# A two-layer transformer with experts on one core: late queries ahead of the scores, next keys behind them, and another order of work where the latent stage begins

**Profiler page.** One profiled execution on the slowest core, in us unless ns is written; L12 is line 12 of the kernel. 1 busy time (PEld: TensorE's weight loads), 2 busy tenths in 40 slices (PEclk: granted clock), 3 DMA queues, 4 the chain that ended last, 5 costly groups with the idle time before them and its releaser, 6 DMA issues. The chain is left out here.

```text
span 2775.0 us, 61020 instructions
## 1 busy us (share of the span) xinstructions
PE 2649.2 (95%) x18023; PEld 1838.3 (66%) x18024; DVE 1515.7 (55%) x4435; ACT 1101.0 (40%) x2902; POOL 903.2 (33%) x1743
## 2 busy tenths in 40 slices
PE   8999999999999999998899988999999999999698
PEld 5777776777777767775566645665666665656597
DVE  4555555555555555555666645655556655554332
ACT  2443444334434443343366623443334433334222
POOL 2121112222211222221455526444444344440343
PEclk9999999999999999999899999999999999999799
DMA  7000000000000000002588841000010000100351
GB/s 243 4 9 7 9 9 9 9 9 3 7 7 9 9 9 9 9 4 99 173 255 254 198 127 38 26 22 22 22 39 27 22 22 22 30 18 5 99 179 26
DMA packets 87780, 145.65 MB, mean 52 GB/s; under 512 B 22418, under 2 KB 64399, under 8 KB 86176
## 3 DMA queue, kind: packets, MB, share of 16 engines
q1 hardware_dynamic: 44320, 84.85, 9.6%
q0 software_dynamic: 20848, 41.09, 5.7%
q10 hardware_dynamic: 22544, 18.89, 2.0%
HBM read 116.17 MB, written 29.51 MB: 53 GB/s over the span
## 5 line engine op out<-in xcount | busy, mean ns | idle before, releaser
L1037 PE MATMUL psG<-W,ctxT 128*125 128x512 f32 (+2 forms) x896 | 406.8, 597 | 4.8 <-DVE v L2754 4.8
L1031 PE MATMUL psG<-ctxT,W 128*128 128x375 f32 (+1 forms) x1024 | 385.6, 524 | 2.8 <-ACT ctxT L1910 1.5
L1031 PEld LDWEIGHTS psG<-ctxT,W 128*128 128x128 f32 x1024 | 189.3, 190 | 161.3 <-issue 106.7
L1678 ACT ACTIVATE probs<-psG,nmax 112x375 f32<-112x375 f32 (+1 forms) x384 | 233.1, 618 | 147.2 <-DVE nmax L2126 147.2
L1037 PEld LDWEIGHTS psG<-W,ctxT 128*125 128x125 f32 (+2 forms) x896 | 160.8, 187 | 180.6 <-issue 170.2
L1025 PEld LDWEIGHTS psG<-hT,W 128*128 128x128 f32 x2304 | 267.3, 194 | 17.1 <-ACT hT L1709 14.8
L1025 PE MATMUL psG<-hT,W 128*128 128x112 f32 x2304 | 272.2, 278 | 1.9 <-ACT hT L1709 1.9
L2126 DVE TENSOR_REDUCE nmax<-psG 112x1 f32<-112x375 f32 (+1 forms) x384 | 208.6, 599 | 64.3 <-PE psG L966 60.2
L664 POOL DMA_INDIRECT slot_table<-stt,st x120 | 114.1, 951 | 340.7 <-DVE qT L2155 124.3
L991 PEld LDWEIGHTS psO<-probsT,v 125*64 125x64 f32 (+2 forms) x3584 | 173.3, 137 | 65.2 <-issue 61.1
L991 PE MATMUL psO<-probsT,v 125*64 125x112 f32 (+2 forms) x3584 | 200.5, 263 | 0.0
(11 more groups left out here) (428 smaller groups left out, 4704.3 us busy)
## 6 DMA issues: line engine op xcount, KB each, us to landing
W<-in_ew SPq DMA_DIRECT2D x64, 384.0 KB, 4.3
expert_rows<-W ACTq DMA_DIRECT2D x144, 128.0 KB
W<-in_ew SPq DMA_DIRECT2D x8, 2048.0 KB, 8.3
ctxT<-in_ctxT SPq DMA_DIRECT2D x16, 375.0 KB, 3.1
kT<-in_ctx SPq DMA_DIRECT2D x16, 375.0 KB
normed_rows<-hrow SPq DMA_DIRECT2D x32, 112.0 KB, 1.9
W<-normed_rows,ids POOLq DMA_INDIRECT x144
slot_table<-stt,st POOLq DMA_INDIRECT x136, 2.1
```

Of the source, the lines that this page charges most:

```text
L1031: mm = nc.tensor.matmul(bank[:, 0:n], wt[:, c, n0 + j * P:n0 + (j + 1) * P], src[:, c, 0:n], start=(c == 0), stop=(c == DC - 1))
L1037: mm = nc.tensor.matmul(bank[0:kn, 0:512], src[:, c, k0:k0 + kn], wt[:, c, n0 + half * 512:n0 + (half + 1) * 512], start=(c == 0), stop=(c ...
L1678: nc.scalar.activation(probs[:, 2 * (u % 2) + i, 0:keys], pair_bank(order, scores_slot(u), i)[0:T, 0:keys], ACT.Exp, bias=nmax[:, h:h + 1] ...
```

**Starting point.**

| | before |
|---|---|
| median of 3 runs | 2773.25 us (2772.94 to 2776.93) |
| profiled execution | 2777.12 us, span 2775.0 us |
| granted TensorE clock, mean | 0.984 |
| TensorE matmul busy | 2649.2 us (95%) |
| VectorE busy | 1515.7 us (55%) |
| ScalarE busy | 1101.0 us (40%) |
| GpSimd busy | 903.2 us (33%) |

**Task.**

```python
x = x + _L0_xcond_ref(_layernorm(x), cond_1024[:, None, :], ctx_1024, ...)   # adaLN, self-attention, cross-attention, GLU
x = x + _L0_ffn_ref(_layernorm(x), ...)                                      # 64 experts, top 8, and a shared one
x = x + _L1_xcond_ref(ctx_1024, _layernorm(x), cond_1024, cond_1024, ...)    # latents attend to context and latents
x = x + _L1_ffn_ref(_layernorm(x), ...)                                      # 8 experts, top 1
```

**Modification.**

- Stage one, all batches but the last: TensorE projects the second half of the cross-attention's queries before the first scores, and behind the first scores the first half of the next batch's self-attention keys (into `psO` bank 0). VectorE copies both there; ScalarE copies the other half of the keys. Routing steps of VectorE move by one place, the last ones behind the last pair.
- Self-attention: VectorE's copy of the first turned tile comes after the products with the inverse sums of tiles 2 and 3.
- Latent stage: the two inverse roots of the twice normalised latents become one, with an epsilon and gain for both. In the entry VectorE empties the values' banks earlier and adds the second batch's rows between its copies. GpSimd's gathers for the third batch stand between the pieces of its work on the second batch's context and latents.
- The loads of the last layer's first two experts are issued behind the loop that loads contexts.

```diff
--- before.py
+++ after.py
@@ -26,6 +26,7 @@
 DFF = 1024
 FC = DFF // P
 EPS = 1e-5
+EPS_TWICE, GAIN_TWICE = EPS * EPS / (1.0 + EPS), 64.0 * (1.0 + EPS)
 QSCALE = 1.0 / 8.0
 TOK = B * T
 RSQRT_SEED = float(0x5F3759DF)
@@ -282,11 +283,11 @@
                 chain(engine.tensor_scalar(t, t, -0.5, 1.5, ALU.mult, ALU.add))
                 chain(engine.tensor_tensor(y, y, t, ALU.mult))
 
-        def inverse_root_column(engine, note, chain, y, var, t, v):
+        def inverse_root_column(engine, note, chain, y, var, t, v, eps=EPS, gain=64.0):
 
             for i in range(1, 3):
-                note(engine.tensor_scalar(v[:, i:i + 1], var, EPS, 64.0 / 4 ** i, ALU.add, ALU.mult))
-            chain(engine.tensor_scalar(v[:, 0:1], var, EPS, 64.0, ALU.add, ALU.mult))
+                note(engine.tensor_scalar(v[:, i:i + 1], var, eps, gain / 4 ** i, ALU.add, ALU.mult))
+            chain(engine.tensor_scalar(v[:, 0:1], var, eps, gain, ALU.add, ALU.mult))
             chain(engine.tensor_scalar(y.bitcast(I32), v[:, 0:1].bitcast(I32), -0.5, RSQRT_SEED - 2.0 ** 31, ALU.mult,
                                        ALU.add))
             for i in range(3):
...
@@ -545,10 +546,6 @@
             sp.dma_start(wkvL, a["wkvL"].rearrange("(c p) n -> p c n", p=P)).then_inc(wL_in, 16)
             sp.dma_start(woL, a["woL"].rearrange("(c p) n -> p c n", p=P)).then_inc(wL_in, 16)
             experts0(L0E, S0)
-            sp.wait_ge(S0.y_full, L0E.NBLK + 1)
-            weights1(0)
-            weights1(1)
-
             def context_of(b):
 
                 sp.wait_ge(lat_ready, b)
@@ -568,6 +565,9 @@
             with sp.Fori(3, B) as b:
                 context_of(b)
                 store_rows1(b - 3)
+            sp.wait_ge(S0.y_full, L0E.NBLK + 1)
+            weights1(0)
+            weights1(1)
             for r in range(B - 3, B):
                 store_rows1(r)
             sp.wait_ge(x3_done, B)
@@ -640,11 +640,13 @@
             chain(nc.gpsimd.tensor_tensor(xn, xs, rs1[:, 0:1].broadcast_to([T, D]), ALU.mult))
             nc.gpsimd.tensor_tensor(xnb, xn, rows[:, 0, :], ALU.add).then_inc(hn1_ready, 1)
 
-            def context_rows(b, done=None):
+            def context_rows(b, done=None, between=None):
 
                 wait_apart(pool, ctx_stats, b + 1)
                 inverse_root(nc.gpsimd, chain, cry[:, 0:NS], cmv[:, 0:NS, 1], crt[:, 0:NS], cve[:, 0:NS])
                 for c in range(NS):
+                    if between:
+                        between(c)
                     e = nc.gpsimd.tensor_scalar(ctxn[:, c, :], ctxr[:, c, :], cmv[0:SC, c, 0:1], cry[0:SC, c:c + 1],
                                             ALU.subtract, ALU.mult)
                     if done and c == NS - 1:
...
@@ -784,31 +786,37 @@
                     for i in range(4):
                         pool.wait_ge(s.y_stored[i], 16 * len(range(i, l.NBLK, 4)) + 16)
 
-            def fetch0(b, reuse):
+            def fetch_slots(b, reuse):
 
                 if reuse:
                     wait_apart(pool, S0.combined, b)
                 wait_apart(pool, S0.compact, b + 1)
                 nc.gpsimd.tensor_copy(st8[:, 0, :], sloti[:, bass.ds(b, 1), :].rearrange("t o k -> t (o k)")).then_inc(S0.staged, 1)
                 wait_apart(pool, S0.staged, B + b)
+
+            def fetch_piece(k):
+
+                nc.gpsimd.indirect_dma_start(
+                    out=yk[:, k, :], out_offset=None, in_=ydram[0],
+                    in_offset=bass.IndirectOffsetOnAxis(ap=st8[:, 0, k:k + 1], axis=0)).then_inc(S0.yk_in[0], 16)
+
+            def fetch0(b, reuse):
+
+                fetch_slots(b, reuse)
                 for k in range(L0E.K):
-                    nc.gpsimd.indirect_dma_start(
-                        out=yk[:, k, :], out_offset=None, in_=ydram[0],
-                        in_offset=bass.IndirectOffsetOnAxis(ap=st8[:, 0, k:k + 1], axis=0)).then_inc(S0.yk_in[0], 16)
-
-            def latents(b):
-
+                    fetch_piece(k)
+
+            def latents(b, between=None):
 
                 wait_apart(pool, lat_stats, b + 1)
-                var, r1, r2, left = cmv[0:T, 3, 1:2], ry[0:T, 3:4], ry[0:T, 1:2], ry[0:T, 0:1]
-                inverse_root_column(nc.gpsimd, note, chain, r1, var, rt[0:T, 0:1], ve[0:T, 0:3])
-                chain(nc.gpsimd.tensor_tensor(left, var, r1, ALU.mult))
-                chain(nc.gpsimd.tensor_tensor(left, left, r1, ALU.mult))
+                r = ry[0:T, 2:3]
                 xb = X[:, bass.ds(b, 1), :].rearrange("t o d -> t (o d)")
                 nc.gpsimd.tensor_tensor(latn[:], xb, cmv[0:T, 3, 0:1].broadcast_to([T, D]), ALU.subtract)
-                inverse_root_column(nc.gpsimd, note, chain, r2, left, rt[0:T, 0:1], ve[0:T, 0:3])
-                chain(nc.gpsimd.tensor_tensor(ry[0:T, 2:3], r1, r2, ALU.mult))
-                nc.gpsimd.tensor_tensor(latn[:], latn[:], ry[0:T, 2:3].broadcast_to([T, D]), ALU.mult).then_inc(lat_ready, 1)
+                if between:
+                    between(NS)
+                inverse_root_column(nc.gpsimd, note, chain, r, cmv[0:T, 3, 1:2], rt[0:T, 0:1], ve[0:T, 0:3], EPS_TWICE,
+                                    GAIN_TWICE)
+                nc.gpsimd.tensor_tensor(latn[:], latn[:], r.broadcast_to([T, D]), ALU.mult).then_inc(lat_ready, 1)
 
             def normalise1(r, reuse=True):
@@ -835,10 +843,22 @@
             pool.wait_ge(S1.table_filled, 16)
             fetch0(0, False)
 
+            def fetch_some(i):
+
+                for k in range(2 * i, 2 * i + 2):
+                    fetch_piece(k)
+
+            def entry():
+
+                fetch0(1, True)
+                fetch_slots(2, True)
+                context_rows(1, between=fetch_some)
+                latents(1, fetch_some)
+                context_rows(2)
+
             def batchL(b, turned, routed):
 
-                if not isinstance(b, int) or b:
-                    latents(b)
+                latents(b)
                 fetch0(b + 1, True)
                 if turned:
                     normalise1(b - 2, turned > 1)
@@ -846,10 +866,11 @@
                     scatter1(b - 3, routed > 1)
                 context_rows(b + 1)
 
-            for b in range(4):
-                batchL(b, max(0, b - 1), max(0, b - 2))
+            entry()
+            for b in range(2, 4):
+                batchL(b, b - 1, b - 2)
             with pool.Fori(4, B - 1) as b:
-                step.enter(b - 4, 49)
+                step.enter(b - 4, 36)
                 batchL(b, 2, 2)
             step.leave(B - 5)
             latents(B - 1)
@@ -1163,12 +1184,14 @@
 
                 dve.next()
                 project_T(wq2, hT2, 512, 4, psO[:, 1, :]).then_inc(dve_full, 1)
-                return {PAIRS // 2: (dve_evac, dve.now())}, {}
-
-            def ranked_queries(r):
-
-                tile_ranks(r)
-                return late_queries()
+                return {PAIRS // 2: (dve_evac, dve.now())}
+
+            def next_keys():
+
+                pe.wait_ge(act_evac, act.now())
+                dve.next()
+                project_T(wk1, hT1, 0, 4, psO[:, 0, :]).then_inc(dve_full, 1)
+                return {0: (dve_evac, dve.now())}
 
             def batch(b, begin, last):
                 self_attention()
@@ -1191,15 +1214,30 @@
                 if not last:
                     pe.wait_ge(hn1_ready, b + 2)
                     transpose_h(hn1)
-                pe.wait_ge(act_evac, q2_done)
-                banks = held(1, 1) if not last else held(0, 1)
+                if last:
+                    pe.wait_ge(act_evac, q2_done)
+                    banks = held(0, 1)
+                    second = None
+                else:
+                    a, d = act.now(), dve.now()
+                    banks = {act.turn: (act_evac, a), 2 + dve.turn: (dve_evac, d)}
+                    second = late_queries()
+                    pe.wait_ge(act_evac, a - 1)
+                    pe.wait_ge(dve_evac, d - 1)
                 if not begin:
                     banks["T"] = (S0.ranks_read, b)
-                attention(FIRST, qT2, kT2, v2, S, SC, spreadA, banks, None if last else lambda side: half_qk(wq1, "q1", side),
-                          late_queries if begin else lambda: ranked_queries(b - 1))
+
+                def late():
+
+                    if not begin:
+                        tile_ranks(b - 1)
+                    if last:
+                        return late_queries(), {}
+                    return second, next_keys()
+
+                attention(FIRST, qT2, kT2, v2, S, SC, spreadA, banks, None if last else lambda side: half_qk(wq1, "q1", side), late)
                 if not last:
-                    for side in range(2):
-                        half_qk(wk1, "k1", side)
+                    project_T(wk1, hT1, 512, 4, bank_for_act()).then_inc(act_full, 1)
                 pe.wait_ge(w_in["o2"], 16)
                 project_out(wo2, oT, IC)
                 if not last:
@@ -1764,7 +1802,7 @@
```

(65 more changed lines are left out.)

**Estimate beforehand.** TensorE, busy 95% of the span, was taken as the bound, so only closing its gaps counts. From 2773.25 us, 13 us for the score gap and 8 us for the latent entry were subtracted: 2752 us, range 2743 to 2764.

**Effect.** New time over old: 0.9864, so faster.

The changed kernel takes 2737.5 us (median, 2731.5 to 2739.3) against 2773.7 us before (the three runs of before and a fourth): 36.1 us less by the medians, ratio 0.9864, 95% interval 0.9847 to 0.9881, or 1.4%. The prediction said 2752 us, 2743 to 2764. The direction was right, the gain was 1.7 times what the sum gave.

What follows compares the result with a forecast made beforehand.

Steps and rivals of the forecast that it cites:

- 13 and 8 us: Predicted savings: about 13 us from the cross-attention's score gap in stage one, about 8 us from the latent stage's entry.
- the first gap: Stage one, TensorE's wait before cross-attention scores, about 1.2 us in fifteen batches: 17.8 us closed, about 13 us net.
- the moved copy: Self-attention, VectorE's first copy moved behind the products: the prediction gave it no term.
- the moved loads: Last layer's weight loads, issued behind the context loop: said to have hundreds of microseconds of room, no gain counted.
- a giveback that was guessed: Stage one, VectorE's moved keys' copy of 0.62 us delays later maxima and exponentials: 0.3 us lost per batch.
- The entry's 8 us: Entry of the latent stage: gains of 2.6, 5.5 and 1.5 us less about 2 us, sum about 8 us.
- The first latents sooner by 2.6 us: Latent stage's entry: dropping the second inverse root, 2.9 us, before the latents was counted as 2.6 us.
- The wait for the first exponentials: Latent stage's entry: row additions moved out of the first maxima's way cut the 6.97 us wait by 5.5 us.
- The clock, 1.5 us: Latent stage's entry: with the 6.97 us wait mostly gone the clock should not fall there again, worth 1.5 us.
- Given back by GpSimd's interleaving: Latent stage's entry: TensorE waits for next context and latents, interleaved with gathers on GpSimd, about 2 us lost.
- The strongest way to the other side: Moved copy costs TensorE over 1.5 us in fifteen batches, interleaving cancels the entry's gain: about 2780 us; chance of slower 0.02.

**Why the prediction was wrong on the size and right on the sign.**

The change made the kernel 36 us faster, 2773.7 to 2737.5 us, because TensorE, busy 95% of the time before and 97% after, lost idle time. The main cause is stage one: its loop takes 77.41 us instead of 79.16 us a batch, 24.9 us in all, of which 1.25 us a batch come from the late queries, whose matmuls now fill the gap in front of the scores, and 0.48 us from a self-attention copy that VectorE makes later. The second cause is the start of the latent stage, 11.6 us shorter, in good part because two weight loads no longer hold up GpSimd's first gather, which begins 7.8 us sooner. The prediction had 13 and 8 us. The way in which the change works was predicted rightly for the first gap; the sum failed on two terms put at nothing, the moved copy and the moved loads, and on a giveback that was guessed. Point by point (the kernel before took 2775.8 us beside the runs in which parts of the change were made alone):

- The gap in front of the cross-attention's scores, taken as 17.8 us of shown idle in fifteen batches less 0.3 us per batch that VectorE would give back. The mechanism was right, the sum mis-sized. With the queries and keys moved alone the kernel took 2757.2 us instead of 2775.8, the loop's period 77.91 us instead of 79.16: 1.25 us in each batch, 18.8 us in all, of the 1.35 us that the gap has by the starts of TensorE's rows. Nothing was given back on VectorE: from the first transposes to the filler behind the last scores TensorE takes 14.11 us before (467.80 to 481.91) and 14.12 us after (460.65 to 474.77). VectorE's copy of 0.62 us found room because the same diff moves a routing step of some 0.4 us out of that stretch, and because VectorE had idle time there (0.23 us before the next maxima in the trace of before); from the first maxima to the next it takes 4.96 us in both kernels. The price of 0.3 us was guessed.
- The self-attention copy moved behind the products was left out of the sum without a reason. It gave 0.48 us in each batch; alone it brought 2766.9 us instead of 2775.8. The wait rows had 3.0 us for it in all; the starts of TensorE's rows had 0.5 us a batch, since the waits fell between matmuls whose rows overlap.
- The loads of the last layer's weights were judged by whether they would still be in time, and that was right: the last layer's wait for them didn't appear. What they had held up was not asked. They were issued at the moment of the last two stores of expert rows, which the latent stage's first gather waits for. Moved alone they brought this gather from 10.4 us behind TensorE's first transpose to 2.6 us behind it, the entry (from that transpose to the output projection of the first latent batch) from 100.5 to 92.2 us and the kernel from 2775.8 to 2768.1 us; put back into the changed kernel they made its entry 5.4 us longer. This is the largest missing term in the entry. The row of the gather named VectorE's write of slots as its releaser, which happened to end 0.7 us before the gather began; with the loads moved alone the gather ran well ahead of that write, released by the DMA of the stores.
- The entry's 8 us were reckoned for a kernel whose gather stays late. There they were too many: with the entry's new order and the single root alone, loads unmoved, the entry was 4.6 us shorter and the kernel took 2772.2 us instead of 2775.8. So the 8 us came near the measured 11.6 us by luck: the larger part of what was measured hangs on the loads, which the sum didn't have.
- The first latents sooner by 2.6 us, as the inverse root is dropped: 2.7 us with the loads unmoved, as said, and 8.7 us with the whole change (35.44 to 26.73 us behind the first transpose). What wasn't seen is that the root counts twice once TensorE waits for GpSimd's second latents: with both roots put back the changed kernel took 2744.8 us, its first latents came 3.4 us later, TensorE waited 6.3 us instead of 1.1 us for the second, and the entry was 10.0 us longer.
- The wait for the first exponentials, 5.5 us of 6.97: it fell by 4.7 us, to 2.27 us. But the order that does it costs 1.3 to 2.5 us before the first latents; with VectorE's old order put back the entry lost at most 2.4 us, and the kernel took 2737.9 us.
- The clock, 1.5 us: it was said not to fall once the long wait was gone. It fell behind the wait of 2.27 us too (0.70 granted in the 5.66 us behind it; before, 0.62 in 5.46 us), so nothing was gained there; only the 64 matmuls ahead of these waits got shorter, 10.37 to 9.80 us.
- Given back by GpSimd's interleaving, 2 us: 1.1 us of wait, and 1.6 us in the 32 matmuls behind it, 14.95 us instead of the 13.33 us that they take with the gathers moved behind. That version takes 2731.8 us, the changed kernel beside it 2734.7 us.

The strongest way to the other side, a copy that makes TensorE wait more than 1.5 us a batch, has no trace in any run. A related trap is real, though: with both halves of the next keys left behind the attention, TensorE waits 1.04 us a batch, in the end for VectorE to read the routing ranks out of the bank that the first transposes need, and the kernel takes 2753.9 us.

In sum, the range failed on two omitted terms, the moved copy (7 to 9 us) and the moved loads (5 to 8 us in the entry), and on a guessed giveback of 4.5 us; the entry's own terms were 3 us too high and hid a part of that.

**What to carry to other kernels.**

For a bottleneck engine, measure a gap by the starts of its rows, at the same instructions around it, rather than by the idle shown, and price every edit of a diff, small moves included. When a transfer is moved, ask twice: will it be in time at its new place, and whose transfers did it slow at its old one. When work is moved into a gap, the place that it leaves is a gap too unless other work goes there. And one trace isn't enough for differences of 1 us: here the start of a gather varied by 1.2 us with nothing changed in front of it.

**What was not expected of the hardware.**

- TensorE's rows overlap: a row's end is 0.17 us later than the next row's start in unbroken work (transposes at 454.86 with 0.36 us, next row at 455.05). Idle of 1.18 us shown stood for 1.35 us. The Trainium skill, "Perfetto Trace Analysis", section "Tensor Engine Instruction (MATMUL, LD_WEIGHTS)", says that the end time of a matmul is estimated by the profiler; these rows agree.
- The gather that waits for the last 256 KB of stores (packets of 0.9 KB) began 9.8 us behind TensorE's first transpose of the latent stage beside a load of 2.2 MB (packets of 7.7 KB), and 10.3 to 11.7 us beside 4.5 MB; without loads it began after 2.6 to 3.8 us.
- The granted clock fell behind two short waits in one order and not in another. After waits of 1.14 and 1.11 us it was 0.72 in the first 5.8 us of the keys' matmuls of the changed kernel, which is time at 1.2 GHz (0.50, as in the 1.17 us from the first latents' transposes on) mixed with time at 2.4 GHz (1.00); after waits of 1.20 and 1.11 us, with VectorE's old order in the entry, it was 1.00. What makes the difference isn't settled by these runs. The rows of the two kernels, the changed one first, by stretch (from:to us, length, busy us of TensorE, its weight loads, VectorE, ScalarE and GpSimd, then the clock, the share of the DMA engines and GB/s):

```profile
1659.22:1665.00 5.78, 5.78 (x10) 2.62 (x11) 2.00 (x8) 0.58 (x1) 0.45 (x2) 0.72 0.17 61
```

```profile
1660.82:1667.00 6.18, 6.18 (x15) 2.92 (x16) 2.65 (x9) 1.15 (x2) 0.89 (x3) 1.00 0.16 56
```
